# A two-layer decoder on one core: where the weights' loads stand in the queue of SyncE, and the tile loops of the second mixture as straight programs

## The chip, the cores and the metric

The kernel runs on one core of a Trainium2 chip. The metric is the device time of one execution in microseconds (us). An engine name in the rows is short: PE is TensorE's matmuls and PEld its weight loads, DVE is VectorE, ACT is ScalarE, POOL is GpSimd, SP is SyncE, which here issues DMAs only. A "q" behind a name is that engine's queue or sequencer.

## The reference, cut to what matters

Input x is 32 sequences of 128 rows of 128 floats, with a context of the same 32 x 128 rows of 96. All is float32. Two layers follow each other.

Layer 0: self-attention with 16 heads of 64 (no mask), a normalisation, a similarity to the context, a normalisation, then a mixture of 8 experts (128 to 512 to 128 with gelu, top 2 of 8, at most 256 rows per expert).

Layer 1: attention with 16 heads, unit-length queries and keys, two learned null keys and a causal mask with distances; cross-attention to the context; then a mixture of 8 experts, top 2 of 8, without a limit:

```
h  = gelu(x @ W1[e] + b1[e])          # 128 -> 512
ye = h @ W2[e] + b2[e]                # 512 -> 128
out = sum over the two chosen e of weight[e] * ye
```

Each layer adds its results to x and normalises.

## The kernel before, in words

Every engine has a program of its own, written by hand; semaphores alone order them. A tile is one sequence of 128 rows, so there are 32. The work on a tile is cut into pieces, and a program goes through "half steps" h: in half step h it does one piece for tile h, another for tile h - 1, a third for tile h + 2 and so on, in an order written out by hand. `h(2)` is the tile two ahead; outside 0 to 31 the piece is left out. `Skewed` (`AQ` for the first layer, `DQ` for the second) holds that order and the counts of the 8 PSUM banks. It has two ways to run an engine's program: `run_straight` writes every half step out; `run` writes out the first and the last ones and puts the rest into a hardware loop (`Fori`, L155) of two half steps, whose waits and addresses come from registers.

The first layer's loop: TensorE turns x of the next tile (`a_x_turn(h(1))`, the last piece of its half step), multiplies by a_wq, a_wk, a_wv (L1967, L1973), then scores, outputs (L2014) and projection by a_wp (L2021). SyncE's queue loads x and context two tiles ahead (L518, L523), x only after POOL has taken x of the tile two before (`x_biased`, L668). Before the loop SyncE issues f_b1, the four weights a_wq, a_wk, a_wv and a_wp (L505 to L508). VectorE waits for all four and scales a_wk (L1442); TensorE waits for that, and for ScalarE's copies of two small turned weights (L922). In its half step 0 SyncE issues, in one go, the 16 loads of the first mixture's experts (L512, L513), 2 MB of zeros into the rows' buffer (L533) and four writes that clear the starts of lists (L538, L539). POOL waits for these clearings (`zeroed`) in its half step 5, where it first scatters rows (L700).

ScalarE issues 8 small loads at its start, waits for POOL's clearing of two tiles (`null_zero`), and issues the loads of the second layer's weights (L901 to L917), 27 in all (`D_LOADS`). Then come its table load (L924) and its first copies.

Between the layers the first mixture gathers up to 256 rows of each expert, runs in straight programs (L2107, L2115), and writes results to memory. In the second layer's half steps POOL picks two result rows for each row (L745), VectorE sums them (L1525), and SyncE loads the finished x (L561) when it is ready. SyncE's half step 0 there again loads 16 expert weights in one go, over those of the first mixture.

The second mixture sorts all chosen rows into 72 tiles of 128 rows of one expert each (`TILES`), whose expert numbers stand in `tile_expert`. `F1` has these pieces in a half step h: TensorE: results of tile h - 1 (`t_down`, L2358, the weights chosen by a register), turn of tile h + 2 (L1936), up of tile h + 1 (L2351). VectorE: copy of the turned tile h + 2 (L1223), sum of results and bias of tile h - 1 (L1870), bias of tile h + 1 (`t_bias`, L1857), copy of an expert's W1 for tile h + 2 (L1863). ScalarE: gelu of tile h + 1 (L1173). POOL keeps the row numbers and scatters results (L841, L848). SyncE loads tile h + 4 (L591). TensorE's `t_down` of the next tile waits until VectorE has taken the results from the one bank they have. TensorE, VectorE, ScalarE and SyncE run `F1` in the loop of two; POOL runs it straight. At each turn of the loop TensorE loads two expert numbers into registers (L2371) and VectorE five (L1882); in the written-out half steps they load what that one step needs.

## Time and profile before

| | us |
|---|---|
| median of 3 runs (1741.19 to 1746.97) | 1742.58 |
| the profiled execution, its own time | 1749.42 |
| its span in the trace | 1747.6 |

| engine | busy us | share of the span |
|---|---|---|
| TensorE, matmuls | 1501.8 | 86% |
| VectorE | 1350.8 | 77% |
| ScalarE | 1298.0 | 74% |
| GpSimd | 1133.0 | 65% |

The span runs from the first to the last instruction of one execution; all times in the rows count from its start. Busy shares are means over stages: the first layer fills about 28 to 586 us, the first mixture 604 to 637, the second layer's loop 637 to 1515, the second mixture 1522 to 1703, the rest is the final sum. The granted clock of TensorE was 0.943 of full speed over the span.

### The profile page before, as it was taken

The page shows a single profiled execution, that of the slowest core. Times are in us where ns is not written, and L with a number is a line of the kernel's source. Part 1 is how long each engine was busy: PE and PEld are TensorE (multiplying, and loading weights), DVE is VectorE, ACT ScalarE, POOL GpSimd, SP SyncE. Part 2 cuts the span into 40 slices and gives each one's busy share as a digit, 9 for nine tenths or more (in the row PEclk, how much of TensorE's full clock was granted, in tenths as well). Part 3 has the DMA queues.
Part 4 walks back from the last instruction along what each step waited for, and adds up shares of the span by engine and source line. Part 5 has one row for each costly group of instructions (what it writes and reads, how often), then busy time and mean ns, then how long its engine had stood idle before and what let it go on. Part 6 is the DMA issues. An engine that isn't in the chain of part 4 may idle for free.

```text
span 1747.6 us, 48640 instructions
## 1 busy us (share of the span) xinstructions
PE 1501.8 (86%) x13734; PEld 1235.3 (71%) x13735; DVE 1350.8 (77%) x4622; ACT 1298.0 (74%) x5074; POOL 1133.0 (65%) x2127
## 2 busy tenths in 40 slices
PE   2699999999998385999999999999999998488880
PEld 2588888889887273677777777777777777388880
DVE  1388888888887424899999999999999996544444
ACT  1477777777775134899999999999999997244445
POOL 2257677777776315677777877777777764256665
PEclk9899999999999586999999999999999998599995
DMA  3700000000000113000000001010100000012214
GB/s 117 175 10 16 17 15 17 14 17 15 17 15 11 52 34 109 13 12 16 17 18 13 15 16 18 14 14 16 18 13 14 16 9 8 28 50 54 54 50 147
DMA packets 69233, 56.56 MB, mean 32 GB/s; under 512 B 20800, under 2 KB 59904, under 8 KB 68992
## 3 DMA queue, kind: packets, MB, share of 16 engines
q1 hardware_dynamic: 55184, 31.03, 6.8%
q0 software_dynamic: 8448, 17.35, 4.4%
q10 hardware_dynamic: 5488, 6.94, 1.1%
q8 instruction: 39, 0.64, 0.2%
q14 instruction: 74, 0.61, 0.1%
HBM read 33.75 MB, written 19.44 MB: 30 GB/s over the span
## 4 chain that ended last, share of the span: by engine, by line
PE 49%; DVE 21%; issue 10%; POOL 7%; DMA 6%; ACT 4%; SPq 2%; ACTq 1%; DVEq 0%; POOLq 0%
PE bank L1936 10%; PE bank L1967 7%; PE bank L2358 4%; DMA picked<-rows_out,picked_row 4%; PE bank L1997 3%; PE bank L1973 3%; PE bank L2014 3%; PE bank L2157 3%; PE bank L2231 3%; DVE norm L1545 3%; PE bank L2021 3%; DVE neg_top L1603 2%; PE bank L2351 2%; DVE probs L1611 2%; DVE probs L1595 2%
## 5 line engine op out<-in xcount | busy, mean ns | idle before, releaser
L1047 ACT ACTIVATE probs<-probs,neg_top 128x130 f32<-128x130 f32 (+1 forms) x1024 | 397.9, 399 | 14.9 <-DVE neg_top L1603 10.8
L1936 PE MATMUL bank<-ident,probs 128*128 128x128 f32 x1624 | 252.8, 284 | 43.6 <-issue 18.1
L1223 DVE COPY pT<-bank 128x512 f32<-128x512 f32 (+2 forms) x272 | 155.4, 573 | 132.2 <-PE bank L1936 129.9
L1936 PEld LDWEIGHTS bank<-ident,probs 128*128 128x128 f32 x1624 | 192.3, 147 | 74.6 <-issue 35.1
L935 ACT ACTIVATE probs<-bank,neg_top 128x128 f32<-128x128 f32 x512 | 180.7, 381 | 33.5 <-DVE neg_top L1240 33.5
L1047 ACT ACTIVATION_READ_ACCUMULATOR probs<-probs,neg_top 128x1 f32 x1024 | 201.8, 197 | 0.0
L2157 PE MATMUL bank<-d_wkv,xT 128*128 128x512 f32 x256 | 140.2, 631 | 16.9 <-DVE null_sims L1586 15.6
L683 POOL TENSOR_TENSOR probs<-probs,inv_sum 128x512 f32<-128x512 f32 x128 | 132.8, 1038 | 32.1 <-DVE inv_sum L1249 32.1
L1173 ACT ACTIVATE oT<-bank,y 128x128 f32<-128x128 f32 x288 | 82.2, 368 | 91.3 <-DVE y L1857 90.2
L783 POOL TENSOR_TENSOR probs<-probs,inv_sum 128x512 f32<-128x512 f32 x128 | 130.7, 1045 | 26.6 <-DVE inv_sum L1630 25.9
L922 ACT ACTIVATE pT<-bank 128x512 f32<-128x512 f32 x192 | 114.7, 598 | 14.9 <-PE bank L1936 14.7
L935 ACT ACTIVATION_READ_ACCUMULATOR probs<-bank,neg_top 128x1 f32 x512 | 113.5, 222 | 0.0
L1967 PEld LDWEIGHTS bank<-xT,a_wq 128*128 128x128 f32 x512 | 82.2, 196 | 41.7 <-issue 23.4
L1967 PE MATMUL bank<-xT,a_wq 128*128 128x128 f32 x512 | 103.1, 284 | 2.0 <-ACT probs L935 1.5
L2358 PE MATMUL bank<-f_w,oT 128*128 x576 | 83.8, 289 | 22.3 <-ACT oT L1173 21.3
L1967 PE MATMUL bank<-xT,a_wk 128*128 128x128 f32 x512 | 100.1, 278 | 0.0
L1240 DVE TENSOR_REDUCE neg_top<-bank 128x4 f32<-128x512 f32 x128 | 87.8, 686 | 11.8 <-PE bank L1997 11.7
L2358 PEld LDWEIGHTS bank<-f_w,oT 128*128 128x128 f32 x576 | 70.5, 193 | 31.2 <-issue 28.6
L1595 DVE TENSOR_TENSOR probs<-bank,alibi 128x512 f32<-128x512 f32 x128 | 86.9, 682 | 1.0 <-PE bank L1936 0.9
L1545 DVE TENSOR_REDUCE norm<-oT 128x8 f32<-128x512 f32 x128 | 84.8, 669 | 2.7 <-ACT oT L1072 2.7
L1611 DVE TENSOR_SCALAR probs<-bank 128x512 f32<-128x512 f32 x128 | 84.6, 681 | 0.9 <-PE bank L2231 0.9
L2178 PE MATMUL bank<-qkT 64*128 64x128 f32 x1024 | 74.4, 285 | 12.0 <-DVE qkT L1223 7.7
(354 smaller groups left out, 4766.1 us busy)
## 6 DMA issues: line engine op xcount, KB each, us to landing
f_w<-in_L_ffn_W SPq DMA_DIRECT2D x32, 256.0 KB, 5.3
probs<-lists SPq DMA_DIRECT2D x72, 64.5 KB, 1.8
f_w<-results_of ACTq DMA_DIRECT2D x8, 512.0 KB, 5.0
ctx_in<-in_ctx SPq DMA_DIRECT2D x64, 48.0 KB, 2.3
xin<-in_x SPq DMA_DIRECT2D x32, 64.0 KB, 1.8
rows_in<-t_b SPq DMA_DIRECT2D x1, 2048.0 KB, 12.6
xin<-X SPq DMA_DIRECT2D x32, 64.0 KB, 1.9
out_x<-X SPq DMA_DIRECT2D x8, 256.0 KB, 2.3
```

The lines of the kernel that those rows point to most:

```text
L683: nc.gpsimd.tensor_tensor(heads, heads, inv_sum[:, g, par * 4:par * 4 + 4].unsqueeze(2).broadcast_to([128, 4, T]), ALU.mult).then_inc(norm ...
L783: nc.gpsimd.tensor_tensor(heads, heads, inv_sum[:, g, par * 4:par * 4 + 4].unsqueeze(2).broadcast_to([128, 4, T]), ALU.mult).then_inc(norm ...
L935: done = nc.scalar.activation(probs[:, g, k, 0:T], b[:, j * T:(j + 1) * T], ACT.Exp, bias=neg_top[:, g, k:k + 1], accum_out=row_sum[:, g, ...
L1047: done = nc.scalar.activation(probs[:, unit % 2, k, first:], sims[:, unit % 2, k, first:], ACT.Exp, bias=neg_top[:, unit, k:k + 1], accum_ ...
L1223: drained(use, name, nc.vector.tensor_copy(out, src(b)))
L1545: nc.vector.tensor_reduce(norm2[:, n * UNIT:(n + 1) * UNIT], squares[n % 2].rearrange("p (h d) -> p h d", d=HD), AX.X, ALU.add).then_inc(d ...
L1595: drained(DQ, f"S{g}{par}", nc.vector.tensor_tensor(sims[:, g, par * 4:par * 4 + 4, NNULL:], b[:, :].rearrange("p (j k) -> p j k", j=4), a ...
L1611: drained(DQ, f"X{g}{par}", nc.vector.tensor_scalar(sims[:, g, par * 4:par * 4 + 4, NNULL:], b[:, :].rearrange("p (j k) -> p j k", j=4), l ...
L1936: return nc.tensor.transpose(out, src, ident[0:k, 0:k])
L1967: done = nc.tensor.matmul(b[:, (2 * c + k) * T:(2 * c + k + 1) * T], w[:, (2 * n + c) * 128:(2 * n + c + 1) * 128], xT[:, s.parity * T:(s. ...
L2157: filled(DQ, f"{w}{half}", nc.tensor.matmul(b[:, :], srcT[:, s.parity * T:(s.parity + 1) * T], weights[:, at + half * BANK:at + (half + 1) ...
L2358: done = nc.tensor.matmul(b[:, 0:D], t_hiddenT[:, s.parity, c, :], f_w2[:, e, c, :], start=(c == 0), stop=(c == FCH - 1))
```

## The change

SyncE's queue. `load_expert` and `clear_rows` issue one part each (one expert; the zeros of two experts). `load_for_later(n)` is called with the half step's number in the first layer: half steps 0 to 3 clear rows, 4 clears the lists, 5 to 12 load one expert each, 13 to 21 load the second layer's weights, which ScalarE no longer issues. In the second layer half steps 0 to 7 load one expert each, 8 loads the biases. x and context of the first two tiles are issued ahead of the four weights of the first layer: x, context, a_wq, a_wk in half step -2, x, context, a_wv, a_wp in half step -1. SyncE's programs of both layers are straight. The 2 MB of zeros are four DMAs instead of one, so POOL waits for 8 instead of 5; d_wkv comes in two halves, so `D_LOADS` is 28.

The second mixture. VectorE does the bias of tile h + 1 first in its half step. VectorE's and TensorE's programs are straight, and a class loads the experts' numbers of six tiles at a time (`BATCH`), into two sets of registers in turn: TensorE's in the half steps whose number is a multiple of 6, VectorE's three half steps earlier. ScalarE and SyncE keep their loops there.

```diff
@@ -28,8 +28,9 @@
 NGROUPS = B // GROUP
 BANKS = 8
 BANK = 512
-D_LOADS = 27
+D_LOADS = 28
 TILES = 2 * B + E
+BATCH = 6
 CHOOSING, PLACING = 9, 5
 SOFTMAX = 4
 LIST = T + B * T
...
+        def row(w, n):
+            return w.rearrange("(a n) -> a n", a=1).broadcast_to([128, n])
+
+        def column(w):
+            return w.rearrange("(n a) -> n a", a=1)
+
+        class TileExperts:
+            def __init__(self, engine, name):
+                self.engine, self.of = engine, {}
+                self.registers = [[engine.alloc_register(f"{name}{u}{n}") for n in range(BATCH)] for u in range(2)]
+
+            def load(self, first):
+                if 0 <= first < TILES and first % BATCH == 0:
+                    n = min(BATCH, TILES - first)
+                    registers = self.registers[first // BATCH % 2][0:n]
+                    self.engine.load(registers, tile_expert[0:1, first:first + n])
+                    for k in range(n):
+                        self.of[first + k] = self.engine.snap(registers[k], min_val=0, max_val=E - 1)
+
         block = ctx.enter_context(nc.Block())
 
 
         @block.sync
         def _(sp):
             sp.dma_start(f_b1[:], L0_ffn_b1.rearrange("e (c p) -> (e c) p", p=128)).then_inc(t_biases_loaded, 16)
-            for tile, w in ((a_wq, L0_attn_w_q), (a_wk, L0_attn_w_k), (a_wv, L0_attn_w_v)):
-                sp.dma_start(tile[:], w).then_inc(a_weights, 16)
-            sp.dma_start(a_wp[:], L0_attn_w_proj.rearrange("(c p) n -> p c n", p=128)).then_inc(a_weights, 16)
-
-            def load_mixture(m, w1, w2):
-                for e in range(E):
-                    sp.dma_start(f_w1[:, e, :], w1[e, :, :]).then_inc(f_weights[m], 16)
-                    sp.dma_start(f_w2[:, e, :, :], w2[e, :, :].rearrange("(c p) n -> p c n", p=128)).then_inc(f_weights[m], 16)
+
+            def load_expert(m, e, w1, w2):
+                sp.dma_start(f_w1[:, e, :], w1[e, :, :]).then_inc(f_weights[m], 16)
+                sp.dma_start(f_w2[:, e, :, :], w2[e, :, :].rearrange("(c p) n -> p c n", p=128)).then_inc(f_weights[m], 16)
+
+            def clear_rows(n):
+                middle = rows_in.rearrange("(e r) n -> e r n", e=E)[2 * n:2 * n + 2, B * T - CAPACITY:B * T + CAPACITY, :]
+                sp.dma_start(middle.rearrange("e (p a) n -> p e (a n)", p=128), zeros[:, 0:8 * D].rearrange("p (e n) -> p e n", e=2))\
+                    .then_inc(zeroed, 16)
+
+            def clear_lists():
+                list_starts = lists[0:E * LIST, :].rearrange("(e r) n -> r e n", e=E)[0:T, :, :]
+                for n, rows in enumerate((list_starts, lists[E * LIST:, :].rearrange("(e r) n -> r e n", e=E))):
+                    sp.dma_start(rows[:, :, 0:D], zeros[:, 0:E * D].rearrange("p (e n) -> p e n", e=E)).then_inc(zeroed, 16)
+                    sp.dma_start(rows[:, :, D:D + 1], spare_row[:, n, :].unsqueeze(2), allow_slow_non_contiguous=True)\
+                        .then_inc(zeroed, 16)
+
+            def load_null_rows(par):
+                sp.dma_start(qk_scale[par * HD:(par + 1) * HD, :], column(L1_attn_q_scale)).then_inc(d_weights, 16)
+                sp.dma_start(k_scale[par * HD:(par + 1) * HD, :], column(L1_attn_k_scale)).then_inc(d_weights, 16)
+                for n in range(NNULL):
+                    for tile, at in ((null_k, 2 * n), (null_v, 2 * n + 1)):
+                        sp.dma_start(tile[2 * par + n::4, par * HD:(par + 1) * HD], L1_attn_null_kv[par::2, at, :]).then_inc(d_weights, 16)
+
+            def load_for_later(n):
+
+                if 0 <= n < 4:
+                    if n == 0:
+                        sp.wait_ge(zeros_set, 1)
+                    clear_rows(n)
+                elif n == 4:
+                    clear_lists()
+                elif 5 <= n < 13:
+                    load_expert(0, n - 5, L0_ffn_W1, L0_ffn_W2)
+                elif n == 13:
+                    sp.dma_start(d_wq[:], L1_attn_Wq).then_inc(d_weights, 16)
+                elif 14 <= n < 16:
+                    half = slice((n - 14) * INNER, (n - 13) * INNER)
+                    sp.dma_start(d_wkv[:, half], L1_attn_Wkv[:, half]).then_inc(d_weights, 16)
+                elif n == 16:
+                    sp.dma_start(d_wo[:], L1_attn_Wout.rearrange("(c p) n -> p c n", p=128)).then_inc(d_weights, 16)
+                elif n == 17:
+                    sp.dma_start(d_g[:], column(L1_attn_norm_g)).then_inc(d_weights, 16)
+                    sp.dma_start(d_b[:], column(L1_attn_norm_b)).then_inc(d_weights, 16)
+                    sp.wait_ge(null_zero, 1)
+                elif 18 <= n < 20:
+                    load_null_rows(n - 18)
+                elif n == 20:
+                    for tile, w in ((x_wq, L1_xattn_Wq), (x_wk, L1_xattn_Wk), (x_wv, L1_xattn_Wv), (x_wo, L1_xattn_Wo)):
+                        sp.dma_start(tile[:], w).then_inc(d_weights, 16)
+                elif n == 21:
+                    for tile, w in ((x_bq, column(L1_xattn_bq)), (x_bk, column(L1_xattn_bk)), (x_bv, row(L1_xattn_bv, D)),
+                                    (x_bo, row(L1_xattn_bo, D)), (d_wr, L1_ffn_Wr), (d_br, row(L1_ffn_br, E))):
+                        sp.dma_start(tile[:], w).then_inc(d_weights, 16)
 
             def load_x(s):
                 if s.start >= UNROLL:
@@ -526,20 +595,15 @@
             def a_half(h):
                 load_x(h(2))
                 load_ctx(h(2))
-                if h.reg is None and h.start == 0:
-                    load_mixture(0, L0_ffn_W1, L0_ffn_W2)
-
-                    sp.wait_ge(zeros_set, 1)
-                    sp.dma_start(rows_in.rearrange("(e r) n -> e r n", e=E)[:, B * T - CAPACITY:B * T + CAPACITY, :]
-                                 .rearrange("e (p a) n -> p e (a n)", p=128), zeros[:, 0:E * 4 * D].rearrange("p (e n) -> p e n", e=E))\
-                        .then_inc(zeroed, 16)
-                    list_starts = lists[0:E * LIST, :].rearrange("(e r) n -> r e n", e=E)[0:T, :, :]
-                    for n, rows in enumerate((list_starts, lists[E * LIST:, :].rearrange("(e r) n -> r e n", e=E))):
-                        sp.dma_start(rows[:, :, 0:D], zeros[:, 0:E * D].rearrange("p (e n) -> p e n", e=E)).then_inc(zeroed, 16)
-                        sp.dma_start(rows[:, :, D:D + 1], spare_row[:, n, :].unsqueeze(2), allow_slow_non_contiguous=True)\
-                            .then_inc(zeroed, 16)
-
-            AQ.run(sp, a_half)
+                if h.start == -2:
+                    for tile, w in ((a_wq, L0_attn_w_q), (a_wk, L0_attn_w_k)):
+                        sp.dma_start(tile[:], w).then_inc(a_weights, 16)
+                elif h.start == -1:
+                    sp.dma_start(a_wv[:], L0_attn_w_v).then_inc(a_weights, 16)
+                    sp.dma_start(a_wp[:], L0_attn_w_proj.rearrange("(c p) n -> p c n", p=128)).then_inc(a_weights, 16)
+                load_for_later(h.start)
+
+            AQ.run_straight(sp, a_half)
 
 
             read(sp, AQ, "L", Seq(B - 1))
...
@@ -570,14 +634,16 @@
             def d_half(h):
                 load_ctx3(h(2))
                 load_x3(h(2))
-                if h.reg is None and h.start == 0:
+                if h.start == 0:
                     read(sp, F0, f"Y{E - 1}", 0)
-                    load_mixture(1, L1_ffn_W1, L1_ffn_W2)
+                if 0 <= h.start < E:
+                    load_expert(1, h.start, L1_ffn_W1, L1_ffn_W2)
+                if h.start == E:
                     read(sp, SETUP, "b1T", 0)
                     sp.dma_start(f_b1[:], L1_ffn_b1.rearrange("e (c p) -> (e c) p", p=128)).then_inc(t_biases_loaded, 16)
 
             read(sp, AQ, "cT", Seq(B - 1))
-            DQ.run(sp, d_half)
+            DQ.run_straight(sp, d_half)
 
...
                 if s.start == 0:
-                    pool.wait_ge(zeroed, 16 * 5)
+                    pool.wait_ge(zeroed, 16 * 8)
...
-            act.wait_ge(null_zero, 1)
-            act.dma_start(d_wq[:], L1_attn_Wq).then_inc(d_weights, 16)
-            act.dma_start(d_wkv[:], L1_attn_Wkv).then_inc(d_weights, 16)
-            act.dma_start(d_wo[:], L1_attn_Wout.rearrange("(c p) n -> p c n", p=128)).then_inc(d_weights, 16)
...
-            for tile, w in ((x_wq, L1_xattn_Wq), (x_wk, L1_xattn_Wk), (x_wv, L1_xattn_Wv), (x_wo, L1_xattn_Wo),
-                            (x_bq, column(L1_xattn_bq)), (x_bk, column(L1_xattn_bk)),
-                            (x_bv, row(L1_xattn_bv, D)), (x_bo, row(L1_xattn_bo, D)),
-                            (d_wr, L1_ffn_Wr), (d_br, row(L1_ffn_br, E))):
-                act.dma_start(tile[:], w).then_inc(d_weights, 16)
...
                 drained(F1, "Y", nc.vector.tensor_tensor(t_out[:, s.parity, :], b[:, 0:D], e_b2[:, e, :], ALU.add))
 
             t_turned, t_bias, t_w1, t_results = map(staged, (t_turned, t_bias, t_w1, t_results))
-            registers = [dve.alloc_register(f"dve_tile_expert{n}") for n in range(5)]
-            experts = {}
...
-                dve.load(registers[0:last + 1 - first], tile_expert[0:1, s.some(last + 1 - first)])
-                values = [dve.snap(r, min_val=0, max_val=E - 1) for r in registers[0:last + 1 - first]]
...
+            experts = TileExperts(dve, "dve_expert")
 
             def tile_step(h):
+                experts.load(h.start + 3)
+                t_bias(h(1), experts.of.get(h.start + 1))
                 t_turned(h(2))
-                t_results(h(-1), experts.get((-1, h.start)))
-                t_bias(h(1), experts.get((1, h.start)))
-                t_w1(h(2), experts.get((2, h.start)))
-
-            F1.run(dve, tile_step, tile_experts)
+                t_results(h(-1), experts.of.get(h.start - 1))
+                t_w1(h(2), experts.of.get(h.start + 2))
+
+            F1.run_straight(dve, tile_step)
...
-                pe.load(registers[0:last + 1 - first], tile_expert[0:1, s.some(last + 1 - first)])
-                values = [pe.snap(r, min_val=0, max_val=E - 1) for r in registers[0:last + 1 - first]]
-                for h in halves:
...
+            experts = TileExperts(pe, "pe_expert")
 
             def tile_step(h):
-                t_down(h(-1), experts.get((-1, h.start)))
+                experts.load(h.start)
+                t_down(h(-1), experts.of.get(h.start - 1))
                 t_turn(h(2))
                 t_up(h(1))
 
-            F1.run(pe, tile_step, tile_experts)
+            F1.run_straight(pe, tile_step)
```

## Rows read from the trace of the kernel before

**Rows 1.** The page: 40 equal slices of the span; and a DMA group.

```profile
PE   2699999999998385999999999999999998488880
...
DMA  3700000000000113000000001010100000012214
...
xin<-in_x SPq DMA_DIRECT2D x32, 64.0 KB, 1.8
```

**Rows 2.** Timeline at the start: start us, us, engine, line, operation [idle before].

```profile
2.79 0.43 SPq L508 DMA_DIRECT2D a_wp<-in_L_attn_w_proj  x1
...
9.19 0.33 ACTq L901 DMA_DIRECT2D d_wq<-in_L_attn_Wq  x1
...
25.99 0.45 ACTq L917 DMA_DIRECT2D d_br<-in_L_ffn_br  x1
...
11.88 0.34 PE L1936 MATMUL bank<-ident,c_wv 64*128 64x64 f32 x1 [11.88 <-DMA c_bt<-in_L_xattn_bt]
...
12.83 0.69 DVE L1442 TENSOR_SCALAR a_wk<-a_wk 128x1024 f32<-128x1024 f32 x1
...
28.24 0.45 PE L1936 MATMUL bank<-ident,xin 128*128 128x128 f32 x1 [15.67 <-ACT o L922]
```

**Rows 3.** DMA issues, 0 to 14 us: KB each, us to landing.

```profile
a_wp<-in_L_attn_w_proj SPq DMA_DIRECT2D x1, 512.0 KB, 8.6
```

**Rows 4.** Timeline of SP's queue, 40 to 100 us.

```profile
57.22 2.14 SPq L538 DMA_DIRECT2D lists<-t_b  x1
...
67.65 4.43 SPq L539 DMA_DIRECT2D lists<-spare_row  x1
...
72.12 1.17 SPq L518 DMA_DIRECT2D xin<-in_x  x1
```

**Rows 5.** Timeline of TensorE, 60 to 80 us.

```profile
78.37 0.48 PE L1936 MATMUL bank<-ident,xin 128*128 128x128 f32 x1 [14.84 <-DMA xin<-in_x]
```

**Rows 6.** Chain of waits, 655 to 800 us: start, us, what.

```profile
667.54 3.53 DMA picked<-rows_out,picked_row
...
686.48 6.86 DMA picked<-rows_out,picked_row
```

**Rows 7.** Timeline of the second mixture, in the loop.

```profile
1575.45 0.97 PEld L2358 LDWEIGHTS bank<-f_w,oT 128*128 128x128 f32 x8 [0.87 <-issue]
...
1577.49 0.97 PEld L2358 LDWEIGHTS bank<-f_w,oT 128*128 128x128 f32 x8
...
1580.36 0.97 PEld L2358 LDWEIGHTS bank<-f_w,oT 128*128 128x128 f32 x8 [0.89 <-issue]
```

**Rows 8.** Timeline of the second mixture, behind the loop.

```profile
1697.02 0.97 PEld L2358 LDWEIGHTS bank<-f_w,oT 128*128 128x128 f32 x8
...
1698.33 0.29 DVE L1223 COPY pT<-bank 128x128 f32<-128x128 f32 x1 [1.13 <-PE bank L1936]
...
1698.53 0.28 DVE L1870 TENSOR_TENSOR v<-bank,a_wk 128x128 f32<-128x128 f32 x1
...
1699.06 0.97 PEld L2358 LDWEIGHTS bank<-f_w,oT 128*128 128x128 f32 x8
```

**Rows 9.** Chain of waits, 330 to 400 us: one projection in each step.

```profile
340.55 1.90 PE bank L2021 x16
...
356.36 1.84 PE bank L2021 x16
```

**Rows 10.** Two lines of POOL: count, ns min/median/max, first and last start.

```profile
L668 POOL TENSOR_TENSOR x_bias<-xin,a_bp x6: 451/454/455, 43.8 to 135.9; 128x128 f32<-128x128 f32 x6
...
L700 POOL TENSOR_TENSOR pool_waits<-ones x2: 182/182/183, 143.6 to 159.5; 1x1 f32<-1x1 f32 x2
```

**Rows 11.** TensorE's register loads in two windows, columns as before.

```profile
L2371 PEldq TENSOR_LOAD <-tile_expert x1: 549/549/549, 1579.3 to 1579.3; - x1
...
L2371 PEldq TENSOR_LOAD <-tile_expert x1: 297/297/297, 1698.1 to 1698.1; - x1
```

**Rows 12.** VectorE's register loads, 1540 to 1690 us.

```profile
L1882 DVEq TENSOR_LOAD <-tile_expert x31: 589/621/1193, 1540.7 to 1687.2; - x31
```

## What I predict, written before the changed kernel was run

> **What bounds the kernel now.** I read the page's 40 slices first [rows 1]. In slices 3 to 12 and 17 to 33 TensorE is busy nine tenths or more, in steady loops; what is lost lies at the edges: slices 1 and 2, 13 to 16, and 34 to 40. So I went to those edges and read there, in this order, the timeline by engine, the DMA issues with their landing, and in the last stage the timeline together with the lines of the register loads. Four places matter.
>
> First, the start. TensorE turns the first small weights at 11.88 us and then stands until 28.24, "15.67 <-ACT o" [rows 2]. The reader is to see why ScalarE is late: from 9.19 to 26.44 its queue issues the loads of the second layer's weights, the first and the last of which stand there, and only then comes to its first copies. The data TensorE itself needs is not what holds it: a_wp, the last of the four weights, is issued at 2.79 and has landed 8.6 us later, at 11.4 [rows 2, 3].
>
> Second, the third input. In its half step 0 SP issues the 16 loads of the experts (4 MB), 2 MB of zeros and the four writes that clear the lists, the first of these at 57.22, the last from 67.65 to 72.08, and only then x of tile 3, at 72.12 [rows 4]. TensorE waits for that x: 14.84 us of idle time before 78.37 [rows 5].
>
> Third, the start of the second layer, where the same 16 loads go out in one go. The picks of the rows, elsewhere 3.53 us, then take 6.86, and both stand in the chain of waits [rows 6].
>
> Fourth, the second mixture (72 tiles). Here the chain runs through TensorE. Weight loads of the last product start at 1575.45, 1577.49 and 1580.36 [rows 7]: one step of the pair takes 2.04 us, the other 2.87. After the loop, in straight steps, they start at 1697.02 and 1699.06, again 2.04, although each such step also loads a register [rows 8]. So 0.83 us of every pair belongs to the loop's edge.
>
> **The start, after.** ScalarE keeps eight small loads, all issued before 9.19, so its first copies can follow the turns at 11.88 at once [rows 2]. What is late next is DVE's scaling of a_wk, 12.83 to 13.52 [rows 2], which needs all four weights. They now stand behind both x and both ctx in SP's queue, 0.2 MB beside their 2 MB. If that leaves a_wp's landing at 11.4, the scaling stays where it is and TensorE's first x turn follows at 13.6; if the four issues ahead put it off by 3 us, the scaling runs from 14.4 to 15.1. I take 13.6, since the bytes are nearly the same: 28.24 - 13.6 = 14.6 us, bounds 13.1 and 14.7. Nothing else in the first half steps hangs on absolute time.
>
> The Trainium skill, "DMA: Bandwidth & Descriptors", section "Issuing engines are not separate DMA queues", says that loads from several engines share the same 16 DMA engines, and that spreading them saves only the issuing time, usually small next to the transfer. Here that issuing time is 17 us on an engine with other work queued behind it, so the usual case is not this one; taken at its word, the rule would leave nothing of the 14.6 us (rival (f)).
>
> **The third input, after.** Each half step now sends x and ctx first and then one part: 0.5 MB of zeros, one expert, or a piece of the second layer's weights. SP's queue is then free for x of tile 3 as soon as POOL has taken x of tile 1, and x loads land in 1.8 us at the median [rows 1]. The stall of 14.8 us goes. I count it whole, bounds 8 (another engine was as late) and 16 (the steps behind the stall are slowed today). The moved loads, some 9 MB over 22 steps of 15.8 us [rows 9], lie beside compute where the page shows the DMA engines at 0 tenths [rows 1]. What is queued behind them is x two tiles ahead, which is not needed for more than a step. POOL's wait for the cleared lists is what could be late next. The last x_biased before it, of the sixth tile, is at 135.9 and the wait at 143.6 [rows 10]; SP begins the clearing one step earlier, near 120 + 1.5. So 22 us are there. In the old kernel the four writes needed 57.22 to 72.08 to issue and landed a few us later, behind 6 MB of backlog [rows 4]. I take the cost as nothing; if they took 30 us instead, 8 us would come back.
>
> **The second layer's start, after.** Only one expert goes out in half step 0, the rest in the seven after it. The late pick returns to about 3.5: 6.86 - 3.53 = 3.3 us, bounds 0 to 6 (below: another wait takes its place; above: other work moves up too). Each later slice goes out right behind its own x load; I count nothing for it, and at worst half a us for a pick that meets one in each of seven steps.
>
> **The second mixture, after.** Three edits act on the same 64 looped tiles. The straight program removes the pair's edge: 32 x 0.83 = 26.6 us. Loading six experts at once adds a longer load, once in six steps, on two engines in different steps (TensorE where h is a multiple of 6, VectorE where h + 3 is).
> TensorE: one register takes 297 ns, two 549 [rows 11], so six take 297 + 5 x 252 = 1.56 us; no row shows six. In a straight step the load starts at 1698.1 and the next product at 1699.06, which waits for VectorE's result, not for the load. In the loop the load ends at 1579.3 + 0.55 = 1579.85 and the product starts at 1580.36, so 0.5 us lies between them [rows 7, 11]. With six: 1698.1 + 1.56 + 0.5 = 1700.16, 1.1 us late. Eleven such loads lie in the looped part: 12 us (bounds 4, if the 0.5 shrinks and part stays hidden, and 20).
> VectorE: five registers took between 589 and 1193 ns [rows 12], six then 0.7 to 1.43. In the tail VectorE turns at 1698.33, sums at 1698.53 and copies the weights right behind [rows 8]; a load begun at 1698.75 ends by 1700.2, some 0.4 for the registers and 0.15 for the bias put the next turn at 1700.75 instead of 1700.37, and TensorE's next product waits for the sum behind it. 0.4 x 11 = 4.4 us, bounds 0 and 8.
> Biases first: the gelu can then start earlier by a tenth or two, but the straight steps hold their 2.04 with the old order already [rows 8], so I count 0.
> Net: 26.6 - 12 - 4.4 = 10.2 us, bounds -1 and 22.
>
> The Trainium skill, "Runtime: NRT & Kernel Launch", section "Instruction fetch mechanics", gives about 200 ns per register for a bulk load. The rows give 250. By the page six registers are 1.2 us, an estimate, and the term on TensorE 8 us instead of 12.
>
> **Sum.** 14.6 + 14.8 + 3.3 + 10.2 = 42.9 us. The profiled execution took 1749.42 (span 1747.6), so 1706.5 by its own time; it lies 6.8 above the median of the timed runs, 1742.58, which I take as the profiler's. So 1742.6 - 42.9 = 1699.7: I say 1699.5.
>
> **Rivals.**
> (a) TensorE's sequencer runs far enough ahead to hide six registers, and VectorE's load is the short one. For: straight steps hide one register wholly. Against: the load starts only 0.96 us before the next product. All 26.6 us stay: 1743 - 14.6 - 14.8 - 3.3 - 26.6 = 1683. The Trainium skill, "Advanced Engine Details and Errata", section "Engine Queue Depths", gives TensorE a queue of 64 instructions, more than a step has weight loads and products; by that rule it would be this case. The row with the 0.96 us speaks for less.
> (b) The batches cost as much as the loop's edges: 26.6 over 22 loads is 1.2 us each, on TensorE what I have, on VectorE three times. For: VectorE's sum stands directly ahead of TensorE's next product. The last stage gains nothing: 1710.
> (c) The cleared lists come late for POOL, or the start waits for a weight: 5 to 10 us come back: 1707.
> (d) Slower: the slices hold up the loads that follow them on the same queue. x lands late in every step, not once. For: behind the full queue x of tile 3, issued at 72.12, is there only at 78.37 [rows 4, 5]. Against: x has a whole step to spare, 15.8 us, and a slice is a twelfth of the old burst. It decides from the point where a slice delays the next x by more than that. If each of 30 slices stops TensorE for the 3.3 us that the burst cost the pick, 99 us are paid against 43 gained: 1799.
> (e) The straight programs starve for instructions, so that the last stage slows as in (b) or worse: 1710 to 1730. Against: the straight steps of the tail keep their pace [rows 8].
> (f) The issuing at the start hid another wait, for data: TensorE stands until 28 us all the same. For: the weights' landing is close to the turns. Against: it is over by 11.4 [rows 3]. 1742.6 - 28.3 = 1714. The Trainium skill's rule on shared DMA engines, above, would have it so.
>
> **Chances.** Forecast 0.60 (its own range 1691 to 1707), (a) 0.10, (b) 0.11, (c) 0.10, (d) 0.03, (e) 0.04, (f) 0.02. The range 1682 to 1715 holds the forecast, (b), (c), (f), most of (a) and part of (e). A change under 0.3% (5 us) can't be told from none. Faster by more: all but (d) and a little of (e), 0.95; within: 0.02; slower: 0.03.
>
> **What would show it.** TensorE's first x turn at 13 to 15 us; no idle time above 2 us before x of tile 3; steps of 15.8 from the second on; POOL not waiting at the cleared lists; the pick at the start of the second layer at 3.5 to 4; in the last stage steps of 2.04 with, every sixth, one about 1.1 longer behind TensorE's load and one 0.4 longer behind VectorE's; the stage from the first to the last tile about 10 us shorter. I am wrong if the idle time at the start moves to DVE's scaling or a weight, if POOL stops in its sixth half step, or if the steps with a load are longer than 3.5 us.

## The result, and the profile after

The changed kernel takes 1701.66 us at the median of 4 runs (1699.85 to 1704.28); the kernel before, on the same chip, 1743.77. The ratio is 0.9759, with a 95% interval from 0.9735 to 0.9782: 42 us less. The forecast was 1699.5, the sum behind it 42.9 us. The profiled execution took 1700.16 us, its span is 1698.4.

The table cuts both profiled executions at the starts of the same products on TensorE (of their weight loads). The marks are single start times from the traces; the times are differences of marks. "Said" is the term of the prediction, 0 where it has none.

| stretch on TensorE | before, us | after, us | gain | said |
|---|---|---|---|---|
| start to the first product of the first output projection | 56.7 | 45.7 | 11.0 | 14.6 |
| from there to the projection of the sixth tile | 94.1 | 77.3 | 16.7 | 14.8 |
| to the 31st tile | 394.5 | 394.1 | 0.3 | 0 |
| to the 32nd, last tile | 17.1 | 14.6 | 2.5 | 0 |
| to the first mixture's first product | 43.2 | 42.9 | 0.3 | 0 |
| to the second layer's first product of weights and values | 96.1 | 92.9 | 3.2 | 3.3 |
| to that of its last tile | 771.6 | 769.2 | 2.4 | 0 |
| to the second mixture's first down product | 57.7 | 59.6 | -1.8 | 0 |
| from that to the last down product | 172.7 | 158.1 | 14.6 | 10.2 |
| rest | 44.0 | 44.0 | 0.0 | 0 |

The four places named ahead hold 45.5 of the 49.3 us between these two executions. Whole times differ by 42.1: the profiled execution of before lies 5.7 us above the median of its runs, that of after 1.5 below. The 2.4 us of the second layer's loop show nothing: the stretch took 765.2 to 774.0 us in the twelve kernels below, whose code there is nearly the same. Nor do the -1.8 behind it: 57.3 to 59.6 us there.

The 2.5 us at the last tile are not the change's. The stretch took 14.6 us in this one execution, and 16.9 to 17.5 in before and in the twelve kernels below, whose code there is the same. Three rows from the views by stretch tell why (from:to, us, busy times of TensorE, its weight loads, VectorE, ScalarE and GpSimd with counts, granted clock, DMA share, GB/s). In before:

```profile
545.19:562.30 17.11, 12.91 (x86) 10.87 (x86) 11.98 (x52) 6.98 (x29) 11.40 (x20) 0.80 0.03 9
```

And in after, the same stretch and the start, from the first x turn to the first projection:

```profile
517.10:531.70 14.60, 10.17 (x86) 8.19 (x86) 11.98 (x52) 7.01 (x29) 11.45 (x20) 1.00 0.03 11
...
16.02:45.66 29.64, 24.98 (x200) 20.50 (x200) 9.04 (x21) 16.95 (x69) 5.77 (x8) 0.94 0.06 22
```

The same 86 products take 12.9 us at a granted clock of 0.80 and 10.2 at 1.00: the upper level (2.4 GHz) all the time against a mean of both. At the start after loses by it: 29.64 us at 0.94, where before had 1.00 and took 28.45 us for the same work. So a stage is read here to 1 or 2 us, and not from one execution alone.

The page after, its TensorE and DMA slices (against [rows 1]): the first slice now has 5, the third input's wait is gone from the second (9 instead of 6), and the last stage has three nines.

```profile
PE   5999999999996577999999999999999999589990
...
DMA  2131111000000111111100001100100100012224
```

**Start.** The timeline (start, us, engine, line, operation, idle time before it) answers [rows 2]:

```profile
5.07 0.47 SPq L603 DMA_DIRECT2D a_wp<-in_L_attn_w_proj  x1
...
12.09 0.34 PE L1962 MATMUL bank<-ident,c_wv 64*128 64x64 f32 x1 [12.09 <-DMA c_bt<-in_L_xattn_bt]
...
12.46 0.33 ACT L963 ACTIVATE o<-bank 128x64 f32<-128x64 f32 x2 [5.71 <-PE bank L1962]
...
13.07 2.01 POOL L713 TENSOR_SCALAR_AFFINE_SELECT alibi<-alibi 128x2048 f32<-128x2048 f32 x1 [3.62 <-DVE alibi L1480]
...
13.32 2.30 DVE L1483 TENSOR_SCALAR a_wk<-a_wk 128x1024 f32<-128x1024 f32 x1 [0.40 <-DMA a_wp<-in_L_attn_w_proj]
...
16.02 0.45 PE L1962 MATMUL bank<-ident,xin 128*128 128x128 f32 x1 [3.25 <-DVE a_wk L1483]
```

ScalarE copies right behind the turns, at 12.46, as said. But the first x turn comes at 16.02 and not at 13.6: VectorE's scaling took 2.30 us where it had taken 0.69, and TensorE stood 3.25 us for it.

**Third input.** SP's queue, against [rows 4]:

```profile
32.04 0.34 SPq L587 DMA_DIRECT2D xin<-in_x  x1
...
47.24 0.33 SPq L587 DMA_DIRECT2D xin<-in_x  x1
...
94.22 0.43 SPq L542 DMA_DIRECT2D lists<-t_b  x1
...
96.71 2.36 SPq L543 DMA_DIRECT2D lists<-spare_row  x1
```

x of tile 3 goes out at 47.24 instead of 72.12, and in the first five steps TensorE's list of waits has no x (against [rows 5]; waited for: us in total, times, longest):

```profile
PE bank L1962 <- DVE v L1264: 0.2, 1, 0.2
PE bank L2047 <- ACT oT L963: 0.2, 1, 0.2
```

The four writes to the lists are issued in 4.9 us, 94.22 to 99.07, and GpSimd's first instruction behind its wait for them starts at 115.9; it waited for nothing there (against [rows 10]; the line's count, ns min/median/max, first and last start):

```profile
L766 POOL TENSOR_TENSOR pool_waits<-ones x32: 182/183/206, 115.9 to 557.6; 1x1 f32<-1x1 f32 x32
```

**Second layer's start.** In the chain of waits the picks stand at their usual length, and the late one of [rows 6] is in it no more:

```profile
622.10 3.54 DMA picked<-rows_out,picked_row
...
636.92 3.52 DMA picked<-rows_out,picked_row
...
727.52 3.78 DMA picked<-rows_out,picked_row
```

**Second mixture.** Weight loads of the last product, as in [rows 7]:

```profile
1558.49 0.97 PEld L2384 LDWEIGHTS bank<-f_w,oT 128*128 128x128 f32 x8
...
1561.37 0.97 PEld L2384 LDWEIGHTS bank<-f_w,oT 128*128 128x128 f32 x8 [0.91 <-issue]
...
1563.41 0.97 PEld L2384 LDWEIGHTS bank<-f_w,oT 128*128 128x128 f32 x8
...
1565.44 0.97 PEld L2384 LDWEIGHTS bank<-f_w,oT 128*128 128x128 f32 x8
...
1567.99 0.97 PEld L2384 LDWEIGHTS bank<-f_w,oT 128*128 128x128 f32 x8 [0.57 <-issue]
```

Steps of 2.04 us with single longer ones between. Of the 158.1 us, 0.8 lie inside the last product; the 71 steps take 157.3, and 71 by 2.04 are 144.8, so 12.5 us are left over. Step by step they are: the first, 1.4; six steps with a long register load of TensorE, 0.84 to 0.96 each, 5.3; the five short loads, 0.10 to 0.15 each and once again in the step behind, 0.8; five steps behind VectorE's long loads, 1.1; eight steps right behind a transfer of instructions, 3.9. The loads themselves (against [rows 11, 12]):

```profile
L519 DVEq TENSOR_LOAD <-tile_expert x12: 806/1220/1558, 1489.3 to 1633.7; - x12
L519 PEldq TENSOR_LOAD <-tile_expert x12: 820/1252/1643, 1491.3 to 1639.2; - x12
```

They come long and short in turn: on TensorE from the second on 1.64, 0.83, 1.48, 0.82, 1.52, 0.82 us and so on. Neither that nor the instruction transfers was in the prediction.

### The profile page after: what moved, and what is told of

Same layout as the page of the kernel before. It is cut to its first block, busy times and chain, and to the rows that moved or that the text cites. A ratio compares the mean times of both kernels' runs of the same rounds, so it can differ in the third digit from the quotient of the medians.

```text
span 1698.4 us, 47556 instructions
## 1 busy us (share of the span) xinstructions
PE 1497.4 (88%) x13734; PEld 1231.4 (73%) x13734; DVE 1342.6 (79%) x4621; ACT 1296.9 (76%) x5074; POOL 1130.1 (67%) x2127
## 4 chain that ended last, share of the span: by engine, by line
PE 51%; DVE 21%; issue 10%; DMA 7%; POOL 6%; ACT 4%; SPq 0%; POOLq 0%; DVEq 0%; ACTq 0%
PE bank L1962 10%; PE bank L1993 7%; DMA picked<-rows_out,picked_row 4%; PE bank L2384 4%; PE bank L1999 4%; PE bank L2023 4%; PE bank L2047 3%; DVE norm L1586 3%; PE bank L2040 3%; PE bank L2257 3%; PE bank L2377 3%; PE bank L2183 3%; DVE neg_top L1644 2%; DVE probs L1652 2%; DVE probs L1636 2%
## 5 line engine op out<-in xcount | busy, mean ns | idle before, releaser
L2183 PE MATMUL bank<-d_wkv,xT 128*128 128x512 f32 x256 | 139.8, 629 | 15.9 <-DVE null_sims L1627 14.6
L963 ACT ACTIVATE pT<-bank 128x512 f32<-128x512 f32 x192 | 114.8, 598 | 13.7 <-PE bank L1962 13.6
L1993 PEld LDWEIGHTS bank<-xT,a_wq 128*128 128x128 f32 x512 | 82.5, 196 | 42.2 <-issue 24.1
L1281 DVE TENSOR_REDUCE neg_top<-bank 128x4 f32<-128x512 f32 x128 | 87.8, 687 | 11.4 <-PE bank L2023 11.3
L963 ACT ACTIVATE qkT<-bank 128x512 f32<-128x512 f32 x130 | 73.9, 600 | 9.9 <-PE bank L1993 6.6
```

The source lines that it names most:

```text
L963: drained(use, name, nc.scalar.activation(out, src(b), func, **kw))
L1993: done = nc.tensor.matmul(b[:, (2 * c + k) * T:(2 * c + k + 1) * T], w[:, (2 * n + c) * 128:(2 * n + c + 1) * 128], xT[:, s.parity * T:(s. ...
L2183: filled(DQ, f"{w}{half}", nc.tensor.matmul(b[:, :], srcT[:, s.parity * T:(s.parity + 1) * T], weights[:, at + half * BANK:at + (half + 1) ...
```

## Experiments

Every kernel below is the changed kernel with one edit, unless it says otherwise. Each was timed against the kernel before on the same chip; the changed kernel's own ratio is 0.9759. Stretches are those of the table, from one profiled execution each. The stretch of the second mixture (first to last down product) took 157.0 to 159.7 us in the five executions in which its code was that of the changed kernel (158.1, 157.8, 157.0, 159.7, 158.8).

### Second layer's weights back on ScalarE

```
 @block.scalar
+    act.wait_ge(null_zero, 1)
+    act.dma_start(d_wq[:], L1_attn_Wq).then_inc(d_weights, 16)
...
 load_for_later(n):
-    elif n == 13:
...
```

> The changed kernel with the second layer's weights issued by ScalarE at the start again, as in the kernel before; everything else as changed. Theory (ScalarE's issue of these 33 loads held its first copies): ScalarE's first copy is late again by some 15 us, the first product of the output projection goes from 45.7 back to about 56.7 us, and the whole from 1701.7 to about 1712 us. Rival (the start was gained by SP's order, x and context ahead of the four weights): the first product of the output projection stays before 50 us, and the whole stays below 1706 us.

Measured: 1711.47 us, ratio 0.9823 (0.9792 to 0.9854). The first projection came at 58.5 us, all the other stretches stayed. In its timeline:

```profile
27.67 1.28 ACT L964 ACT_TABLE_LOAD   x1 [27.67 <-issue]
...
29.44 0.45 PE L1961 MATMUL bank<-ident,xin 128*128 128x128 f32 x1 [16.35 <-ACT o L962]
```

The queue of ScalarE was the cause: with SP's order as changed, TensorE stands 16.35 us for it again. Rival (f) and the rival of the expectation fall. (The loads moved back are 27, `D_LOADS` of before; the expectation's 33 is a slip.)

### The first mixture's loads and the clearing in one burst

```
-                load_for_later(h.start)
+                if h.start == 0:
+                    for n in range(13):
+                        load_for_later(n)
+                elif h.start >= 13:
+                    load_for_later(h.start)
```

> The changed kernel with the clearing and the first mixture's sixteen loads all issued in half step 0, as one burst, and the second layer's weights spread as changed. Theory (the burst of issues on SP's queue delays the third x tile): TensorE waits 8 to 16 us for x again, the first five steps go from 77.3 to 88 to 93 us, and the whole to about 1712 to 1717 us. Rival (the stall went because ScalarE's and SP's loads no longer share the DMA engines in the first 50 us): the wait for x is below 4 us, and the whole stays below 1705 us.

Measured: 1709.41 us, ratio 0.9818 (0.9783 to 0.9853); the five steps took 88.5 us instead of 77.3. The timeline shows x of tile 3 issued behind the burst, and the wait:

```profile
56.73 0.68 SPq L587 DMA_DIRECT2D xin<-in_x  x1
...
61.77 0.48 PE L1966 MATMUL bank<-ident,xin 128*128 128x128 f32 x1 [9.77 <-DMA xin<-in_x]
```

The burst on SP's queue makes the stall, and the rival (a wait below 4 us) falls. The stall is 5 us shorter than before's. SP took 25.0 us from x of tile 2 (31.69) to x of tile 3, against 27.4 in before, and that x was there 5.0 us after its issue instead of 6.3; why is not shown. The whole came out 3 us below its expected range.

### The second mixture's loads in one burst

```
-                if 0 <= h.start < E:
-                    load_expert(1, h.start, L1_ffn_W1, L1_ffn_W2)
-                if h.start == E:
+                if h.start == 0:
+                    for e in range(E):
+                        load_expert(1, e, L1_ffn_W1, L1_ffn_W2)
```

> The changed kernel with the second mixture's sixteen loads and its biases all issued in half step 0 of the second layer. Theory (one pick of the early steps waits behind the burst): the first product of the second layer's output projection is 3 us later, and the whole is 1702 + 3 = 1705 us, with 1 to 6 us more as bounds. Rival (the 3.2 us between the two kernels there came from something else, such as the granted clock): the same time as the changed kernel within 1 us.

Measured: 1702.69 us, ratio 0.9754 (0.9712 to 0.9795): the whole can't tell 3 us. The stretch can: 95.95 us to the second layer's first product of weights and values, as in before (96.08), against 92.6 to 93.1 in all the others. And a late pick stands in the chain again:

```profile
658.52 6.31 DMA picked<-rows_out,picked_row
```

### The second mixture's edits taken apart

Four kernels. With VectorE and TensorE in their loops again, with the register loads of before and the biases third:

```
-            F1.run_straight(pe, tile_step)
+            F1.run(pe, tile_step, tile_experts)
...
-            F1.run_straight(dve, tile_step)
+            F1.run(dve, tile_step, tile_experts)
```

> The changed kernel with the second mixture of VectorE and TensorE as before: loops of two half steps, their register loads of five and of two words, biases third. Theory: a pair of steps takes 2.04 + 2.86 us again, the stretch from the first to the last second product goes from 158.1 to 172.7 us, and the whole from 1701.7 to about 1716 us. Rival (what was lost at the edges was waiting for the tile's load, which SP's loop still brings late): the pair stays near 4.4 us and the whole below 1706 us.

With the biases third, programs straight:

```
-                t_bias(h(1), experts.of.get(h.start + 1))
                 t_turned(h(2))
                 t_results(h(-1), experts.of.get(h.start - 1))
+                t_bias(h(1), experts.of.get(h.start + 1))
```

> The changed kernel with VectorE's order of the second mixture as before (biases third, behind the turn's copy and the results), its program still straight. Theory (the bias has a whole step of cover): the stretch from the first to the last second product stays 158.1 us within 1.5, the whole at 1701.7. Rival (ScalarE waits for the bias when it comes third, up to the 0.45 us of the two operations ahead of it in each of 71 steps): 10 to 30 us more, the whole at 1712 to 1733 us.

With TensorE alone in its loop, and its register loads of before:

```
-            F1.run_straight(pe, tile_step)
+            F1.run(pe, tile_step, tile_experts)
```

> The changed kernel with TensorE alone in its loop of two half steps again, with its register load of two numbers and its branch at each loop's edge; VectorE stays straight, biases first. Theory (the edge of a pair was TensorE's own load and branch): the pair of steps takes 4.8 to 4.9 us again, the stretch from the first to the last second product 170 to 173 us, the whole about 1715 us; and the eleven transfers of instructions of 16 KB, one behind each of which the changed kernel has a longer step, are gone, since they were TensorE's. Rival (the edge was VectorE's load of five numbers, 0.59 and 1.19 us in turn): the pair takes about 4.2 us, the stretch below 160 us, and the whole below 1704 us.

With VectorE alone in its loop, and its register loads of before, but the biases first:

```
-            F1.run_straight(dve, tile_step)
+            F1.run(dve, tile_step, tile_experts)
```

> The changed kernel with VectorE alone in its loop of two half steps again, with its register load of five numbers (0.59 and 1.19 us in turn) and its branch at each loop's edge, biases first; TensorE stays straight. Seen so far, from the first to the last second product: 158.1 us with both straight, 164.1 with TensorE alone in its loop, 172.9 with both in loops and biases third. Theory (the two engines' edges add up, since VectorE's comes at its own place in the pair and TensorE waits for what VectorE makes): 158.1 + 8.8 = 167 us, or some 3 us less with the biases first; the whole at 1707 to 1711 us. Rival (VectorE has time to spare, and its edge costs only where TensorE's loop has an edge too): 158 to 160 us, the whole at 1702 us.

| kernel | whole, us | ratio (95%) | first to last down product, us | against 158.1 |
|---|---|---|---|---|
| both in loops, biases third | 1717.57 | 0.9864 (0.9830 to 0.9898) | 172.9 | 14.8 |
| TensorE in its loop | 1708.65 | 0.9776 (0.9753 to 0.9798) | 164.1 | 6.0 |
| VectorE in its loop | 1707.63 | 0.9793 (0.9747 to 0.9839) | 163.5 | 5.3 |
| biases third | 1702.85 | 0.9747 (0.9730 to 0.9765) | 161.6 | 3.5 |

The three parts add up: 6.0 + 5.3 + 3.5 = 14.8, each uncertain by the 1 to 2 us that the stretch varies. They are net figures: an engine back in its loop also loses its loads of six, and TensorE the transfers of instructions. Both in loops gave the 172.9 us that were expected, and its rival (the tile's load) fell. For TensorE alone, both readings missed: the pair takes 4.62 us, between 4.2 and 4.9. For VectorE, the rival (an edge that costs nothing beside a straight TensorE) fell, and 163.5 is the expected 167 less the "some 3 us" for the biases.

The edge itself is more TensorE's than VectorE's. Over two steps of 2.04 us the pair has 0.80 with both in loops (4.88) and 0.54 with TensorE alone. With VectorE alone, the pairs without a load of TensorE have 0.11 and 0.55 in turn, behind its short and its long load of five.

The biases were expected to be worth nothing (within 1.5 us), by the rival 10 to 30. The whole time does not show them. The stretch does: 161.6 us, above all five of the changed kernel's code. In the lists of waits ScalarE's gelu, in the changed kernel, waits for TensorE:

```profile
ACT oT L1214 <- PE bank L2377: 74.3, 71, 1.9
```

and with the biases third, for VectorE's bias:

```profile
ACT oT L1214 <- DVE y L1898: 77.6, 69, 2.1
```

In the undisturbed step this costs nothing: most steps are 2.04 us there too. But a step with a register load of TensorE takes 2.5 us behind a short one and 3.15 behind a long one, against 2.2 and 2.9 with the biases first: 0.3 us, eleven times.

### Numbers by two, and by eight

```
-BATCH = 6
+BATCH = 2
```

> The changed kernel with two experts' numbers in each register load instead of six (36 loads on each engine). Seen in the changed kernel: TensorE's loads of six take 0.82 and 1.5 us in turn and lengthen a step by 0.14 and 0.87 us, so some 0.68 us of a load is hidden. Theory (what is hidden is a fixed time, and a load of two takes 0.55 us as in the kernel before): no step is lengthened by a load any more, the stretch goes from 158.1 to about 152 us, and the whole to about 1696 us. Rival (each load has a price of its own, as at a loop's edge): 36 loads by 0.15 to 0.85 us, the stretch at 157 to 182 us, the whole at 1701 to 1725 us.

```
-BATCH = 6
+BATCH = 8
```

> The changed kernel with eight experts' numbers in each register load (9 loads on each engine). Loads of six took 0.82 us from tiles 0, 12, 24, ... and 1.5 us from tiles 6, 18, 30, ... Theory (what is dear is where the load begins: from a multiple of four numbers they come four at a time, from elsewhere one at a time, some 0.25 us each; a load of eight always begins at such a multiple, and is two): all loads take about 0.55 us, none lengthens a step, the stretch from the first to the last second product goes from 158.1 to about 152 us, the whole to about 1696 us. Rival 1 (the price goes by the count of numbers, 0.25 us each): 2 us for each load, 9 by 1.3 us beyond what is hidden, the stretch at 163 us. Rival 2 (the second set of registers is the dear one): the loads still come short and long in turn.

Measured: by two 1694.91 us, ratio 0.9701 (0.9684 to 0.9718); by eight 1694.57, ratio 0.9700 (0.9683 to 0.9716). Both are faster than the changed kernel. The stretch is 153.1 and 153.3 us. The loads, by two first:

```profile
L519 PEldq TENSOR_LOAD <-tile_expert x36: 532/538/723, 1486.8 to 1639.3; - x36
```

and by eight:

```profile
L519 DVEq TENSOR_LOAD <-tile_expert x9: 594/721/828, 1484.0 to 1620.2; - x9
L519 PEldq TENSOR_LOAD <-tile_expert x9: 588/592/797, 1486.0 to 1626.1; - x9
```

On TensorE eight numbers cost 0.59 us, less than six (0.82 or 1.5) and little more than two (0.54); on VectorE eight cost 0.59 to 0.83. The rival of the run by two (a price for each load) falls. So do both of the run by eight: the price does not go by the count, and no load is long in turn with a short one. One rule fits all the rows: a load that begins at a multiple of four numbers takes them four at a time, any other one at a time, and each taking is some 0.25 to 0.3 us. Eight are two; six from tile 12 are three (four, one, one: 0.82), from tile 6 six (1.5); VectorE's five in the kernel before were two or five (0.59, 1.19 [rows 12]); TensorE's two were two. Behind its loop the kernel before loads four numbers a step on VectorE, from tiles 66 and 67 in 0.97 us, from tile 68 in 0.36 (count, ns min/median/max, first and last start):

```profile
L1882 DVEq TENSOR_LOAD <-tile_expert x2: 966/966/967, 1691.9 to 1693.9; - x2
...
L1882 DVEq TENSOR_LOAD <-tile_expert x1: 357/357/357, 1696.8 to 1696.8; - x1
```

That it is the address in memory which counts, and not something else with the same period, these runs don't separate.

A load costs a step only what goes beyond its cover: on TensorE the short load of 0.82 us lengthens a step by 0.14, the long one of 1.5 by 0.87, those of 0.54 and 0.59 by nothing in most places and by 0.15 in the others where no transfer of instructions (below) is near, but for one of 0.36 by two, in which VectorE stood as well. So about 0.68 us of each is covered. The run by two also says that the load alone is not the edge of a pair on TensorE: it loads two numbers in two steps, as the loop of before did, and mostly at no cost. In that loop the load starts 1.8 us into its step, behind the loop's branch, and by two 0.9.

With the loads out of the way, by eight, 7.6 us are still above 2.04 a step, and they lie in other places:

```profile
q8 instruction: 11, 0.18, 0.6%
```

This is the DMA view from 1500 to 1640 us: eleven transfers of instructions, 16 KB each (0.18 MB), 13 us apart and 0.9 to 1.4 us long. Before has none of that queue from 1540 to 1690, nor has the kernel with TensorE alone in its loop: they are of TensorE's straight program. (Another queue, q14, brings 8 KB a time; the four steps behind it that no 16 KB transfer touches take 2.04 to 2.05 us.) In ten of the eleven places the step right behind the transfer is longer, by 0.2 to 1.1 us; in the eleventh it is the step in which it runs. What they wait for, in the list of waits of that kernel, is the tile in eight places. In two it is a scatter of results, for which VectorE's sum stands and TensorE behind it; the last, 0.2 us, stays open:

```profile
PEld bank L1962 <- DMA probs<-lists: 4.2, 8, 0.9
...
DVE v L1911 <- DMA results_of<-v,tile_rows: 1.3, 2, 0.9
```

The kernel before shows one such place too, behind its loop, where its program is written out. One 16 KB transfer runs at 1693.2 us (queue view from 1690 to 1698), and the next tile is late:

```profile
q8 instruction: 1, 0.02, 1.1%
...
1695.92 0.14 PEld L1936 LDWEIGHTS bank<-ident,probs 128*128 128x128 f32 x1 [0.83 <-DMA probs<-lists]
```

That step took 2.90 us, from 1694.12 to 1697.02. It is the one right ahead of the step of 2.04 that the prediction reads in [rows 8].

The Trainium skill, "Runtime: NRT & Kernel Launch", section "Instruction fetch mechanics", says that instructions come in blocks of 16 KiB, by a queue of the engine's own, and that crossing into a block is mostly hidden. The size agrees with the trace's 16 KB. Here the crossings were not hidden, though in ten of the eleven places not because TensorE had no instructions: another transfer was late.

### The tile's row loaded ahead of the wait

```
+                start = sp.value_load(tile_start[0:1, s.some(1)], min_val=0, max_val=E * LIST + E * T - T)
                 if s.start >= 2:
                     sp.wait_ge(t_index_kept, s.times(1, -1))
-                sp.dma_start(t_in[:, s.parity, :], lists[bass.ds(sp.value_load(tile_start[0:1, s.some(1)], min_val=0, max_val=E * LIST + E * T - T), T), :]).then_inc(tile_loaded[s.parity], 16)
+                sp.dma_start(t_in[:, s.parity, :], lists[bass.ds(start, T), :]).then_inc(tile_loaded[s.parity], 16)
```

> The changed kernel with SP's register load of a tile's first row put ahead of SP's wait for the free buffer, in the second mixture's loop; 0.5 us less from the free buffer to the issue of the tile's load. Theory (a transfer of TensorE's instructions delays the next tile's load, and the step behind it waits up to 0.83 us for it): the waits for tiles are shorter by up to 0.5 us in each of eleven places, the stretch from the first to the last second product goes from 158.1 to about 155 us, the whole to about 1698.5 us. Rival (the longer steps wait for the instructions themselves, not for the tile): nothing changes.

Measured: 1698.16 us, ratio 0.9715 (0.9692 to 0.9737). The stretch is 155.3 us, as the theory had it, and no wait for a tile is left in its list of TensorE's weight loads, of which this is the first line. The rival falls:

```profile
PEld bank L2385 <- issue: 10.7, 25, 1.1
```

SP now issues the load 0.16 us behind the free buffer instead of 0.87 (medians). So these steps wait for the tile and not for instructions, and an instruction transfer costs them only as long as the tile's load has no time to spare. How the transfer holds up the load is not shown.

### GpSimd's mask behind the scaling

```
             pool.wait_ge(alibi_scaled, 1)
+            pool.wait_ge(wk_scaled, 1)
             nc.gpsimd.affine_select(out=alibi[:].rearrange("p g a j k -> p (g a j) k"),
```

> The changed kernel with GpSimd's mask of the distances waiting for VectorE's scaling of the key weights. Theory (VectorE's scaling, which begins 0.25 us after GpSimd's mask, waits for the mask's end; in the kernel before it began 0.23 us ahead of the mask and took 0.69 us): the scaling takes 0.69 us instead of 2.30, TensorE's first turn of an x tile comes at 14.4 us instead of 16.0, and the first product of the output projection at 44.1 instead of 45.7 us; the whole is 1.6 us less. Rival (the scaling is long because the weights' transfers write the same memory at that time): it takes 2 us again, and nothing is won; the mask, now 2.5 us later, delays the first softmax by nothing to 1 us.

Measured: 1700.81 us, ratio 0.9716 (0.9688 to 0.9744), the first projection at 43.3 us. The timeline:

```profile
13.64 0.69 DVE L1484 TENSOR_SCALAR a_wk<-a_wk 128x1024 f32<-128x1024 f32 x1 [0.72 <-DMA a_wp<-in_L_attn_w_proj]
...
14.55 2.01 POOL L714 TENSOR_SCALAR_AFFINE_SELECT alibi<-alibi 128x2048 f32<-128x2048 f32 x1 [5.11 <-DVE a_wk L1484]
...
14.73 0.44 PE L1963 MATMUL bank<-ident,xin 128*128 128x128 f32 x1 [1.64 <-DVE a_wk L1484]
```

The scaling takes 0.69 us although the weights landed 0.3 us later than in the changed kernel, and the first turn is 1.3 us earlier. The rival (the weights' transfers slow it) falls. The whole time can't tell 1.3 us. By chance the run by two shows the same without the edit: there a_wp landed earlier and VectorE came first.

```profile
12.93 0.69 DVE L1483 TENSOR_SCALAR a_wk<-a_wk 128x1024 f32<-128x1024 f32 x1
13.06 2.43 POOL L713 TENSOR_SCALAR_AFFINE_SELECT alibi<-alibi 128x2048 f32<-128x2048 f32 x1 [3.62 <-DVE alibi L1480]
...
14.02 0.45 PE L1962 MATMUL bank<-ident,xin 128*128 128x128 f32 x1 [1.60 <-DVE a_wk L1483]
```

Whoever starts first works at its own pace, the other ends late: the scaling ends at 15.6 us whether it began at 13.32 (changed kernel) or 13.65 (weights on ScalarE), 1.97 to 2.30 us long; and the mask takes 2.43 instead of 2.01 when it is second. The Trainium skill, "SBUF — State Buffer", section "SBUF: two separate sides", has the rule: VectorE and GpSimd share a pair of ports, whoever starts first holds it for the whole instruction, and the other is blocked. For VectorE it names operations in a mode that uses two ports and, against a GpSimd operation that reads SBUF, those with two inputs there. These rows agree with the order; that the scaling ran in such a mode, no row says.

### Three edits at once

Numbers by eight, the mask behind the scaling, the row ahead of the wait:

```
-BATCH = 6
+BATCH = 8
...
+                start = sp.value_load(tile_start[0:1, s.some(1)], min_val=0, max_val=E * LIST + E * T - T)
...
+            pool.wait_ge(wk_scaled, 1)
```

> The changed kernel with three edits of the runs before at once: eight experts' numbers in a register load, GpSimd's mask behind VectorE's scaling, SP's register load ahead of its wait. If the three add up: 5.3 us from the loads of eight, 1.5 to 2.4 us from the start, and 4.4 us from the tiles (the eleven long steps of the run with eight, each shorter by at most 0.55 us): the stretch at about 148 us, the first product of the output projection at 43.3 us, the whole at about 1690 us. Rival (with the loads short, another wait takes the place of the tile's): the stretch stays at 152 us, and the whole at 1694 us.

Measured: 1688.46 us (1686.47 to 1692.69), ratio 0.9669 (0.9650 to 0.9688): faster than the changed kernel and than the kernel before. The stretch is 148.3 us, the first projection at 42.5, as if they added up. In TensorE's waits the tile has shrunk from the 4.2 us of the run by eight to 0.3, and the rival (another wait takes its place) falls:

```profile
PEld bank L1964 <- DMA probs<-lists: 0.3, 1, 0.3
```

## Why the prediction was right, and where it was not

**The start** (said 14.6, was 11.0, outside its bounds of 13.1 to 14.7). The cause was right: ScalarE's issuing, and the scaling as what is late next. But TensorE's idle time moved to the scaling, 3.25 us, and the prediction had named just that as a sign of being wrong; the first x turn at 16.02 lies outside its 13 to 15. The step that failed took the scaling's 0.69 us from [rows 2] as its price wherever it stands. Of the 3.6 us, 0.5 are a_wp's landing (the scaling begins at 13.32 instead of 12.83), 1.6 the mask ahead of it, 0.3 the turn, which comes 0.4 us behind the scaling and not 0.1, and 1.2 the granted clock of 0.94 in this execution. The row that would have warned was next to the one that I used: in before GpSimd's mask began 0.23 us behind the scaling.

```profile
13.06 2.32 POOL L647 TENSOR_SCALAR_AFFINE_SELECT alibi<-alibi 128x2048 f32<-128x2048 f32 x1 [3.62 <-DVE alibi L1439]
```

A half-us delay, which I allowed for, turned their order round. The run by two, in which it stayed, has the first projection at 42.2 us, 14.5 ahead of before. The eight other kernels with the same start have it at 44.3 to 45.4, 11.3 to 12.4 ahead.

**The third input** (said 14.8, was 16.7, bounds 8 to 16). The mechanism was right; the size lies 0.7 above its upper bound. The stall of 14.84 is gone, and with it 1.9 us of slowed steps behind it, for which that bound had allowed 1.2. There, from 78.3 us, before has TensorE at the lower level (1.2 GHz), behind 14.8 us in which it stood; after has 1.00 over the whole stretch (columns as above):

```profile
78.30:81.80 3.50, 3.43 (x16) 3.43 (x17) 0.00 (x0) 1.64 (x4) 0.00 (x0) 0.50 0.00 0
```

The lists were in time, as worked out.

**The second layer's start** (said 3.3, was 3.2). Right; the burst brings it back.

**The second mixture** (said 10.2, was 14.6). The edge of 0.83 us for each pair was read rightly. Above 2.04 us a step, before holds 27.1 us in its 71 steps, 24.9 of them in its pairs, where I had 26.6; after holds the 12.5 us told above. 27.1 - 12.5 = 14.6. What was off is what comes in place of the edge:

- TensorE's loads: 12 us said, 6.1 measured, since every other load of six takes 0.82 us and not 1.56, and since 0.68 us instead of 0.5 are hidden. That the price goes by the count of registers was the error, and it came from two sizes [rows 11], both taken one at a time. VectorE's spread from 589 to 1193 [rows 12], which I took as mere bounds, held the answer, and its four numbers in 0.97 or 0.36 us behind the loop still more plainly.
- VectorE's loads: 4.4 said, 1.1 measured.
- The straight program's instructions: 0 said, 3.9 us lost in the steps behind their transfers. Rival (e) named instructions, but by another path (TensorE starving for them) and at a higher price. Its "against" (the straight steps of the tail keep their pace) was read from a step of 2.04 us; the one ahead of it, of 2.90, follows such a transfer.
- The first step: 0 said, 1.4 measured; it had 1.1 in before as well.

The biases are no further term of this sum. I counted 0; at third place they would have made the loads 3.5 us dearer. The undisturbed step that I looked at [rows 8] can't show what an order is worth in a disturbed one.

**The rest.** Rival (a) was half true, in that a part of each load is hidden; its 1683 us lies 5 below what the three edits reach. (b), (c), (d) and (f) did not come. That the sum of 42.9 fits the 42.1 of the medians so well is luck in part: the start was 3.6 too high, the mixture 4.4 too low, the third input 1.9 too low, and the four places hold 45.5 us in the profiled executions. Why these two differ by 7 us more than the medians is not settled; 2.5 of it is the granted clock at the last tile of the first layer.

## What to carry to other kernels

Where an operation is moved by half a us, look at what runs beside it on the other engines, not only at what it waits for: a duration from a trace holds for its neighbourhood. Price a batched register load by where it begins as well as by its length, and choose a batch of which every load begins alike. A straight program saves a loop's edge but brings transfers of instructions, so give the loads that stand on the path some slack first. Where a trace is to show that a step keeps its pace, look at all such steps: one more than the two of [rows 8] would have shown the late tile.

## What the runs showed of the hardware that I had not expected

- A register load of eight numbers took 0.59 us on TensorE, of six 0.82 or 1.5, of two 0.54; of four on VectorE 0.36 or 0.97.
- VectorE's scaling (128x1024) took 0.69 us alone or ahead of GpSimd's mask, and 1.97 to 2.32 us when it began behind the mask's start.
- TensorE's straight program drew a transfer of 16 KB every 13 us, and a step at it was 0.2 to 1.1 us longer, in ten places of eleven because a tile's load or a scatter of results came late.
